# Four casting DMAs of the second layer moved from between GpSimd's sums to ahead of the first routing, and two weight pieces exchanged, in a two-layer kernel with experts

## Chip, cores and metric

One Trainium2 chip, 8 NeuronCores, one image of the batch per core; the cores exchange nothing. The metric is the device time of the slowest core in microseconds.

## What is computed

The reference, cut to what matters here: two blocks, each a spatial mixer followed by a mixture of eight experts on all 256 pixels of a core's image.

```
x = x + L0_conv(ln_c(x))        # deformable attention
t = tokens(x)
t = t + L0_ffn(ln_t(t))         # 8 experts, 2 chosen per token
x = x + L1_conv(ln_c(x))        # channel attention
t = t + L1_ffn(ln_t(t))         # 8 experts again

def ffn(x):                     # both layers
    comb = weights of the 2 chosen experts, 0 for the others   # the routing
    for e in range(8):
        h = gelu(x @ W1[e] + b1[e])        # 128 -> 512
        y = h @ W2[e] + b2[e]              # 512 -> 128
        out = out + y * comb[:, e]
```

All eight experts are computed for every pixel, and the routing enters as a factor of 0 or more.

## The kernel before

**Precision.** Each expert's matmuls are done three times in a rounded format (fp32r): high part of the weights times high part of the data, high times low, low times high (L447, L448, L449). So every weight needs a rounded copy (`wh`) and a rest (`wl` = raw minus rounded). Weights come in 16 experts (8 of layer 0, 8 of layer 1) of 512 KB, each split into two pieces of 128x512: piece 2e holds W1 of expert e, piece 2e+1 holds its W2. There are 32 pieces.

**Where the parts come from.** `raw` is a ring of six slots, filled by SyncE's queue (L319); the load of expert e waits until both pieces of expert e-6 have been split (L318). For experts 0 to 4 the rounded copy is made by ScalarE (L579). From expert 5 on it is a casting DMA that GpSimd issues and that reads the weights from HBM a second time (`weights_hi`, L954). The rest `wl` is a subtraction: on VectorE for pieces 0, 1, 2, 4, 5 (L713), on GpSimd for the other 27 (`weights_lo`, L949), in the order of the tuple `LO_POOL` (L67).

**The expert loop** (`experts(n)` on every engine). TensorE works through 17 units (15 pairs of 128-wide tiles of the hidden layer, then two single ones), four units ahead with the first matmul (`hidden`) of the second (`output`). ScalarE applies Gelu (L651) and mostly rounds (L660), VectorE makes the low part `hl` (L893). When an expert's output is complete, VectorE multiplies it by its routing weight (`weigh`, L907, into one of two buffers `prod`). GpSimd adds the products of experts 0 to 5 into `acc` (L975); between two such sums it subtracts the next pieces. VectorE adds the product of expert 6 itself (L922) and that of expert 7 into `x_moe` (L926). After L922 TensorE turns `acc` (L418), then the last product (L421), and the statistics of the next norm follow (L720).

**The order on GpSimd** is the program's order: in layer 0 the square root of the second norm (`root(1)`, L959), then the casting DMAs of `POOL_CASTS["norm1"]`, then `experts(0)`, which first waits for the routing (`comb_done`, after L863 on VectorE), and runs

```
for e in range(E - 2):
    weights_hi(POOL_CASTS_WINDOW[n][e])
    weights_lo(POOL_LO_WINDOW[n][e])
    pool.wait_ge(prod_done, n * E + e + 1)
    ...
    tt(acc[:], (resid[n] if e == 0 else acc)[:], prod[:, e % 2], ALU.add).then_inc(acc_done, 1)
```

In layer 0 the subtractions ahead of the six sums are 3, 2, 2, 2, 2 and 0; behind the last sum stands one more (`POOL_LO["acc"]`).

Of the kernel before, what the change touches and what calls it, by code (L numbers as in the profile page):

```python
# [63 lines left out]
LO_ON = ["dve" if i in LO_DVE else "pool" for i in range(PIECES)]  # L64


LO_POOL = (3, 6, 8, 7, 10, 9, 12, 11, 14, 13, 15) + tuple(range(16, 24)) + (24, 26, 25, 28, 27, 30, 29, 31)  # L67
LO_POOL = tuple(i for i in LO_POOL if LO_ON[i] == "pool")
LO_ORDER = dict(dve=LO_DVE, pool=LO_POOL)


HI_PIECES = dict(dist=2, samples=2, x1t=3, xh=1, cb=2)
LO_PIECES = dict(samples=1, kv=1, sim=1, norm1=1, resid=1)
POOL_CASTS = dict(softmax=2, norm1=5)
POOL_LO = dict(softmax=1, acc=1, norm2=2, chexp=1, norm3=2)
POOL_LO_WINDOW = ((3, 2, 2, 2, 2, 0), (3, 2, 2, 2, 0, 0))
POOL_CASTS_WINDOW = ((0, 1, 1, 1, 1, 0), (0, 0, 0, 0, 0, 0))

KEEP = dict(start=12, offsets=7, samples=4, kv=1, softmax=7, norm=7, input=2, outer=6, first=1, q=1)
LEAD = 4  # L80
# [26 lines left out]
def metaformer(nc, x, xt, params, weights_in, out):  # L107
    ctx = ExitStack()
    with ctx:
# [9 lines left out]
        def flat(a):  # L119
            return a.rearrange("p a b -> p (a b)")  # L120
# [3 lines left out]
        def col(name):  # L124
            return par[:, COL[name][0]:COL[name][1]]
# [148 lines left out]
        def w_rows(w, i):  # L274

            e = i // 2
            k = i % 2 * J
            return flat(w[e // E][:, e % E, k:k + J])

        def raw_rows(i):  # L280
            return raw[:, i // 2 % RAW, i % 2 * HID:(i % 2 + 1) * HID]

        def loaded(e):

            return w_in[e % RAW], 16 * (e // RAW + 1)
# [5 lines left out]
        def rounded(i):  # L291

            return (w_hi, turn(HI_ON, i)) if HI_ON[i] == "act" else (w_cast[i // 2 - CAST_FROM], 16)
# [15 lines left out]
        @block.sync  # L309
        def _(sp):  # L310
            sp.dma_start(xt_in[:], xt).then_inc(xt_in_done, 16)
            for e in range(2 * E):
                if e == 1:
                    sp.dma_start(x_c[:], x).then_inc(x_in, 16)
                if e >= RAW:

                    for i in (2 * (e - RAW), 2 * (e - RAW) + 1):
                        sp.wait_ge(*split_off(i))  # L318
                sp.dma_start(raw[:, e % RAW, :], weights_in[e // E, e % E]).then_inc(w_in[e % RAW], 16)  # L319
            sp.wait_ge(prod_done, E)  # L320
            sp.wait_ge(comb_t_sb, 1)
            sp.dma_start(rows, comb_t[:]).then_inc(rows_out, 16)
            sp.wait_ge(rows_out, 16)
            for (a, b), done in zip(ROW_PARTS, rows_in):
                one = rows[a:b].rearrange("(o e) x -> o (e x)", o=1)
                sp.dma_start(flat(cb[:, a:b]), one.to_broadcast([P, (b - a) * PIX])).then_inc(done, 16)
            sp.wait_ge(moe_done, 2)
            sp.dma_start(out, x_moe[1][:]).then_inc(out_done, 16)
            sp.wait_ge(out_done, 16)
# [607 lines left out]
        @block.gpsimd  # L937
        def _(pool):
            tt = nc.gpsimd.tensor_tensor
            pieces = iter(LO_ORDER["pool"])  # L940

            casts = iter(range(CAST_FROM, 2 * E))

            def weights_lo(count):

                for i in [next(pieces) for _ in range(count)]:
                    pool.wait_ge(*loaded(i // 2))
                    pool.wait_ge(*rounded(i))
                    tt(w_rows(wl, i), raw_rows(i), w_rows(wh, i).bitcast(F32), ALU.subtract).then_inc(w_lo["pool"], 1)  # L949

            def weights_hi(count):

                for e in [next(casts) for _ in range(count)]:
                    nc.gpsimd.dma_start(flat(wh[e // E][:, e % E]), weights_in[e // E, e % E])\  # L954
                        .then_inc(w_cast[e - CAST_FROM], 16)

            def root(m):
                pool.wait_ge(var_done, m + 1)
                tt(rstd[:], mv[:, :, 1], half[:], ALU.pow).then_inc(root_done, 1)  # L959

            def experts(n):

                pool.wait_ge(comb_done, n + 1)
                for e in range(E - 2):
                    weights_hi(POOL_CASTS_WINDOW[n][e])
                    weights_lo(POOL_LO_WINDOW[n][e])
                    pool.wait_ge(prod_done, n * E + e + 1)
                    if e == 0:
                        pool.wait_ge(resid_done, n + 1)
                        if n == 1:  # L970

                            pool.wait_ge(moe_done, 1)
                    else:
                        pool.wait_ge(acc_done, n * (E - 2) + e)
                    tt(acc[:], (resid[n] if e == 0 else acc)[:], prod[:, e % 2], ALU.add).then_inc(acc_done, 1)  # L975

            nc.gpsimd.memset(half[:], -0.5).then_inc(pool_const, 1)
            pool.wait_ge(pool_const, 1)
            root(0)
            pool.wait_ge(x_in, 16)  # L980
            pool.wait_ge(first_in, 16)
            pool.wait_ge(par_in, 16)
            tt(xb[:], x_c[:], col("b_out").to_broadcast([P, PIX]), ALU.add).then_inc(xb_done, 1)
            pool.wait_ge(cent_done, 1)
            weights_lo(POOL_LO["softmax"])
            weights_hi(POOL_CASTS["softmax"])
            root(1)
            weights_hi(POOL_CASTS["norm1"])
            experts(0)
            weights_lo(POOL_LO["acc"])  # L990
            root(2)
            weights_lo(POOL_LO["norm2"])
            pool.wait_ge(wde_done, 1)
            weights_lo(POOL_LO["chexp"])
            root(3)
            weights_lo(POOL_LO["norm3"])
            experts(1)


# [56 lines left out]
```

## Time and profile before

| | |
|---|---|
| median of 3 runs | 90.9 us (90.74 to 95.82) |
| profiled execution, time | 91.25 us |
| its span on the slowest core | 89.4 us (cores: 88.2 to 89.4) |
| TensorE matmul busy | 77.6 us (87%) |
| VectorE / ScalarE / GpSimd busy | 61.5 / 59.8 / 52.6 us |
| granted TensorE clock | 1.0 of full speed on the core shown |
| DMA traffic | 15.86 MB, mean 177 GB/s |

The profiled execution is one run of its own, so its 91.25 us stand beside its own span; the 1.85 us between them lie outside the first and last instruction. In the rows, times are us from the span's start on core 3; the number behind it is the length of the row's busy time. "[0.36 <-POOL acc L975]" says that the engine was idle for 0.36 us before the row, and what ended the wait. Layer 0's experts run from about 23 to 51 us, the channel attention to about 60 us, layer 1's experts from there to the end.

### The profile page before, as it was taken

How to read it: one execution, taken by the hardware profiler on the slowest of the kernel's cores; microseconds unless marked ns; L12 is line 12 of the kernel's file. 1: busy time of each engine (PE TensorE's matmuls, PEld its weight loads, DVE VectorE, ACT ScalarE, POOL GpSimd, SP SyncE). 2: the span in 40 equal slices, each digit the busy share in tenths (PEclk: the TensorE clock that was granted, in tenths of full speed). 3: DMA queues.
4: the chain of work that ended last, by engine and by line, in shares of the span. 5: the costliest groups of instructions: out<-in, count | busy, mean ns of one | idle time of the engine just before them, and what ended most of it. 6: DMA issues, size and time to landing. Idle time of an engine off the chain costs nothing.

```text
span 89.4 us, 1691 instructions; the slowest of 8 cores (88.2 to 89.4 us)
## 1 busy us (share of the span) xinstructions
PE 77.6 (87%) x550; PEld 63.9 (71%) x550; DVE 61.5 (69%) x171; ACT 59.8 (67%) x140; POOL 52.6 (59%) x60
## 2 busy tenths in 40 slices
PE   5937876989999999999998498589999989999950
PEld 2304633744799989999997446337998899999940
DVE  1053489857797736669987863556687799998790
ACT  4105697594699999999798012824998985867800
POOL 1030005376805799999999358387007999998300
PEclk9999999999999999999999999999999999999999
DMA  0989998806989999998999750600000383000001
GB/s 9 202 245 291 293 321 319 258 6 214 405 245 300 242 284 335 357 328 304 377 311 324 258 194 0 218 24 0 0 0 1 22 206 138 0 0 0 0 0 59
DMA packets 4920, 15.86 MB, mean 177 GB/s; under 512 B 552, under 2 KB 1200, under 8 KB 4912
## 3 DMA queue, kind: packets, MB, share of 16 engines
q1 hardware_dynamic: 3040, 9.58, 35.6%
q0 software_dynamic: 1584, 5.77, 20.8%
q10 hardware_dynamic: 288, 0.41, 1.9%
q8 instruction: 4, 0.07, 0.3%
q14 instruction: 4, 0.03, 0.1%
HBM read 15.62 MB, written 0.14 MB: 176 GB/s over the span
## 4 chain that ended last, share of the span: by engine, by line
PE 32%; POOL 21%; ACT 15%; issue 13%; DVE 11%; DMA 4%; POOLq 0%; DVEq 0%; ACTq 0%
POOL wl L949 13%; POOL acc L975 5%; DMA xt_in<-in_xt 4%; ACT pH L651 4%; PE pY L447 4%; PE pY L449 4%; PE pY L448 4%; PE pH L447 3%; POOL rstd L959 3%; PE pH L448 3%; PE pH L449 3%; ACT wh L579 2%; ACT hh L660 2%; DVE xn L729 2%; ACT L567 1%
## 5 line engine op out<-in xcount | busy, mean ns | idle before, releaser
L949 POOL TENSOR_TENSOR wl<-raw,wh 128x512 fp32r<-128x512 f32 x27 | 34.2, 1288 | 13.7 <-DVE comb L881 5.7
L651 ACT ACTIVATE pH<-pH,par 128x256 f32<-128x256 f32 x60 | 24.1, 452 | 4.8 <-PE pH L449 3.2
L893 DVE TENSOR_TENSOR hl<-pH,hh 128x512 fp32r<-128x512 f32 x30 | 20.3, 689 | 6.5 <-ACT hh L660 4.6
L447 PE MATMUL pY<-hh,wh 128*128 128x256 f32 x64 | 18.5, 289 | 0.6 <-DVE hl L893 0.6
L339 PE MATMUL pH<-idle 128*128 128x512 bf16 x64 | 17.7, 411 | 0.9 <-DVE idle L928 0.9
L449 PE MATMUL pY<-hl,wh 128*128 128x256 f32 x64 | 18.0, 281 | 0.0
L448 PE MATMUL pY<-hh,wl 128*128 128x256 f32 x64 | 17.8, 279 | 0.0
L447 PE MATMUL pH<-xh,wh 128*128 128x256 f32 x56 | 16.0, 286 | 0.0
L448 PE MATMUL pH<-xh,wl 128*128 128x256 f32 x56 | 15.8, 283 | 0.0
L449 PE MATMUL pH<-xl,wh 128*128 128x256 f32 x56 | 15.8, 282 | 0.0
L660 ACT ACTIVATE hh<-pH 128x512 fp32r<-128x512 f32 x20 | 12.0, 599 | 1.7
L447 PEld LDWEIGHTS pY<-hh,wh 128*128 128x128 f32 x64 | 12.1, 189 | 1.0 <-POOL wl L949 0.6
L448 PEld LDWEIGHTS pY<-hh,wl 128*128 128x128 f32 x64 | 12.1, 190 | 0.0
L449 PEld LDWEIGHTS pY<-hl,wh 128*128 128x128 f32 x64 | 12.0, 188 | 0.0
L339 PEld LDWEIGHTS pH<-idle 128*128 128x128 bf16 x64 | 6.8, 109 | 7.3 <-issue 2.2
L449 PEld LDWEIGHTS pH<-xl,wh 128*128 128x128 f32 x56 | 10.7, 190 | 0.0
L448 PEld LDWEIGHTS pH<-xh,wl 128*128 128x128 f32 x56 | 10.7, 190 | 0.0
L447 PEld LDWEIGHTS pH<-xh,wh 128*128 128x128 f32 x56 | 10.6, 189 | 0.0
L573 ACT ACTIVATE xn<-xn,rstd 128x128 f32<-128x128 f32 x4 | 1.6, 403 | 10.4 <-POOL rstd L959 10.4
L907 DVE SCALAR_TENSOR_TENSOR prod<-pY,par,cb 128x256 f32<-128x256 f32 x16 | 7.6, 478 | 1.1 <-ACT cb L645 0.9
L959 POOL TENSOR_TENSOR rstd<-mv,half 128x2 f32<-128x2 f32 x4 | 2.9, 712 | 9.0 <-DVE mv L722 9.0
L975 POOL TENSOR_TENSOR acc<-acc,prod 128x256 f32<-128x256 f32 x10 | 7.4, 740 | 1.1 <-DVE prod L907 0.8
(213 smaller groups left out, 119.2 us busy)
## 6 DMA issues: line engine op xcount, KB each, us to landing
raw<-in_weights SPq DMA_DIRECT2D x16, 512.0 KB, 7.3
wh<-in_weights POOLq DMA_DIRECT2D x11, 512.0 KB, 8.7
cb<-comb_rows SPq DMA_DIRECT2D x2, 384.0 KB, 5.1
par<-in_params ACTq DMA_DIRECT2D x1, 249.5 KB, 8.9
par<-in_params ACTq DMA_DIRECT2D x1, 152.0 KB, 4.1
xt_in<-in_xt SPq DMA_DIRECT2D x1, 128.0 KB, 3.9
x_c<-in_x SPq DMA_DIRECT2D x1, 128.0 KB, 6.0
out<-x_moe SPq DMA_DIRECT2D x1, 128.0 KB, 1.7
```

What stands on the lines that cost most here:

```text
L339: mm(pH[1][:], idle[:].to_broadcast([P, P]), idle[:].to_broadcast([P, 4 * P]), start=True, stop=True)
L447: mm(bank, hi, mh, start=first, stop=False)
L448: mm(bank, lo, mh, start=False, stop=False)
L449: return mm(bank, hi, ml, start=False, stop=last)
L579: fn(w_rows(wh, i), raw_rows(i), ACT.Copy).then_inc(w_hi, 1)
L651: last = fn(one, one, ACT.Gelu, bias=col(f"b1_{n}")[:, t:t + 1])
L660: fn(ring(hh, K), unit_bank(u), ACT.Copy).then_inc(hi_act, 1)
L893: tt(ring(hl, K), unit, ring(hh, K).bitcast(F32), ALU.subtract).then_inc(lo_done, 1)
L907: stt(prod[:, e % 2], pY[e % 2][:, 0:PIX], col(f"b2_{n}")[:, e:e + 1], cb[:, e], ALU.add, ALU.mult)\
L949: tt(w_rows(wl, i), raw_rows(i), w_rows(wh, i).bitcast(F32), ALU.subtract).then_inc(w_lo["pool"], 1)
L959: tt(rstd[:], mv[:, :, 1], half[:], ALU.pow).then_inc(root_done, 1)
L975: tt(acc[:], (resid[n] if e == 0 else acc)[:], prod[:, e % 2], ALU.add).then_inc(acc_done, 1)
```

## The change

Three lines of tables and the call that used one of them:

```diff
-LO_POOL = (3, 6, 8, 7, 10, 9, 12, 11, 14, 13, 15) + ...
+LO_POOL = (3, 6, 7, 8, 10, 9, 12, 11, 14, 13, 15) + ...
...
-POOL_CASTS = dict(softmax=2, norm1=5)
+POOL_CASTS = dict(softmax=2, norm1=9)
...
-POOL_CASTS_WINDOW = ((0, 1, 1, 1, 1, 0), (0, 0, 0, 0, 0, 0))
...
                 for e in range(E - 2):
-                    weights_hi(POOL_CASTS_WINDOW[n][e])
                     weights_lo(POOL_LO_WINDOW[n][e])
```

The casting DMAs of experts 12 to 15 (layer 1's last four) are now issued right behind those of experts 7 to 11, before the routing of layer 0. Pieces 7 and 8 change places in GpSimd's order. The numbers of lines behind the removed ones fall by one or two (L949 becomes L948, L954 becomes L953, L975 becomes L973).

GpSimd between the second norm's square root and the first sum, before; `w_hi` counts ScalarE's rounded pieces, `w_in3` and `w_in4` the arrival of experts 3 and 4 in the raw ring:

```order
L959 TENSOR_TENSOR rstd<-mv,half 128x2 [waits var_done]
L954 DMA wh0<-in_weights 128x1024
L954 DMA wh1<-in_weights 128x1024 x4
L949 TENSOR_TENSOR wl0<-raw,wh0 128x512 [waits w_hi,w_in3,comb_done]
L949 TENSOR_TENSOR wl0<-raw,wh0 128x512 [waits w_hi,w_in4]
L949 TENSOR_TENSOR wl0<-raw,wh0 128x512 [waits w_hi,w_in3]
L975 TENSOR_TENSOR acc<-resid0,prod 128x256 [waits resid_done,prod_done]
```

The same place in the changed kernel:

```order
L958 TENSOR_TENSOR rstd<-mv,half 128x2 [waits var_done]
L953 DMA wh0<-in_weights 128x1024
L953 DMA wh1<-in_weights 128x1024 x8
L948 TENSOR_TENSOR wl0<-raw,wh0 128x512 [waits w_hi,w_in3,comb_done]
L948 TENSOR_TENSOR wl0<-raw,wh0 128x512 [waits w_hi,w_in3]
L948 TENSOR_TENSOR wl0<-raw,wh0 128x512 [waits w_hi,w_in4]
L973 TENSOR_TENSOR acc<-resid0,prod 128x256 [waits resid_done,prod_done]
```

Four more DMAs stand ahead of the wait for the routing, and the piece of expert 4 comes third instead of second.

GpSimd behind the first sum of layer 0, up to the third one, before:

```order
L954 DMA wh1<-in_weights 128x1024
L949 TENSOR_TENSOR wl0<-raw,wh0 128x512 [waits w_cast5,w_in5]
L949 TENSOR_TENSOR wl0<-raw,wh0 128x512 [waits w_hi,w_in4]
L975 TENSOR_TENSOR acc<-acc,prod 128x256 [waits acc_done,prod_done]
L954 DMA wh1<-in_weights 128x1024
L949 TENSOR_TENSOR wl0<-raw,wh0 128x512 [waits w_cast6,w_in0]
L949 TENSOR_TENSOR wl0<-raw,wh0 128x512 [waits w_cast5,w_in5]
L975 TENSOR_TENSOR acc<-acc,prod 128x256 [waits acc_done,prod_done]
```

The same place in the changed kernel:

```order
L948 TENSOR_TENSOR wl0<-raw,wh0 128x512 [waits w_cast5,w_in5]
L948 TENSOR_TENSOR wl0<-raw,wh0 128x512 [waits w_hi,w_in4]
L973 TENSOR_TENSOR acc<-acc,prod 128x256 [waits acc_done,prod_done]
L948 TENSOR_TENSOR wl0<-raw,wh0 128x512 [waits w_cast6,w_in0]
L948 TENSOR_TENSOR wl0<-raw,wh0 128x512 [waits w_cast5,w_in5]
L973 TENSOR_TENSOR acc<-acc,prod 128x256 [waits acc_done,prod_done]
```

One DMA is gone ahead of each of the four pairs of subtractions (two of the four are shown). Nothing moves on the other engines.

## Rows read from the trace of the kernel before

**Rows 1.** The page's chain that ended last, shares by engine.

```profile
PE 32%; POOL 21%; ACT 15%; issue 13%; DVE 11%; DMA 4%; POOLq 0%; DVEq 0%; ACTq 0%
```

**Rows 2.** Windows: PE, PEld, DVE, ACT, POOL busy; clock; DMA share; GB/s.

```profile
24.00:33.00 9.00, 9.00 (x78) 9.00 (x78) 6.18 (x23) 8.68 (x21) 4.90 (x6) 1.00 1.06 274
...
34.00:48.80 14.80, 14.80 (x126) 14.65 (x125) 11.85 (x21) 13.70 (x32) 14.59 (x17) 1.00 1.04 334
```

**Rows 3.** Timeline of VectorE at the end of layer 0: start, length, instruction.

```profile
47.59 0.41 DVE L893 TENSOR_TENSOR hl<-pB,hh 128x256 fp32r<-128x256 f32 x1
48.02 0.48 DVE L907 SCALAR_TENSOR_TENSOR prod<-pY,par,cb 128x256 f32<-128x256 f32 x1
48.86 1.40 DVE L922 TENSOR_TENSOR acc<-acc,prod 128x256 f32<-128x256 f32 x1 [0.36 <-POOL acc L975]
50.18 0.47 DVE L907 SCALAR_TENSOR_TENSOR prod<-pY,par,cb 128x256 f32<-128x256 f32 x1
...
51.35 0.30 DVE L720 BATCH_NORM_STATS2 bns<-pA 128x6 f32<-128x128 f32 x1 [0.16 <-PE pA L421]
```

**Rows 4.** Chain that ended last, in order of time, at the same place.

```profile
48.76 1.22 POOL wl L949
```

**Rows 5.** Timeline of VectorE at the end of layer 1.

```profile
84.98 0.41 DVE L893 TENSOR_TENSOR hl<-pB,hh 128x256 fp32r<-128x256 f32 x1
85.31 0.48 DVE L907 SCALAR_TENSOR_TENSOR prod<-pY,par,cb 128x256 f32<-128x256 f32 x1
85.82 0.43 DVE L922 TENSOR_TENSOR acc<-acc,prod 128x256 f32<-128x256 f32 x1
86.29 0.48 DVE L907 SCALAR_TENSOR_TENSOR prod<-pY,par,cb 128x256 f32<-128x256 f32 x1
```

**Rows 6.** Timeline of TensorE: first matmul of expert 3, and the end of layer 0.

```profile
31.04 0.28 PE L447 MATMUL pH<-xh,wh 128*128 128x256 f32 x1
...
48.58 0.28 PE L449 MATMUL pY<-hl,wh 128*128 128x256 f32 x1
50.41 0.46 PE L418 MATMUL pA<-par,acc 128*128 128x128 f32 x2 [1.55 <-DVE acc L922]
```

**Rows 7.** Timeline of GpSimd, from the first casting DMAs to the second sum.

```profile
18.23 1.24 POOL L954 DMA_DIRECT2D wh<-in_weights  x2
...
21.50 2.69 POOL L954 DMA_DIRECT2D wh<-in_weights  x5
27.26 1.29 POOL L949 TENSOR_TENSOR wl<-raw,wh 128x512 fp32r<-128x512 f32 x1 [3.07 <-DVE comb L863]
29.58 2.54 POOL L949 TENSOR_TENSOR wl<-raw,wh 128x512 fp32r<-128x512 f32 x2 [1.03 <-ACT wh L579]
...
33.34 2.54 POOL L949 TENSOR_TENSOR wl<-raw,wh 128x512 fp32r<-128x512 f32 x2
35.83 0.74 POOL L975 TENSOR_TENSOR acc<-acc,prod 128x256 f32<-128x256 f32 x1
36.51 0.57 POOL L954 DMA_DIRECT2D wh<-in_weights  x1
```

**Rows 8.** Timeline of VectorE: the products of experts 0, 1 and 5.

```profile
30.80 0.48 DVE L907 SCALAR_TENSOR_TENSOR prod<-pY,par,cb 128x256 f32<-128x256 f32 x1 [0.46 <-ACT cb L645]
...
34.68 0.47 DVE L907 SCALAR_TENSOR_TENSOR prod<-pY,par,cb 128x256 f32<-128x256 f32 x1
...
45.43 0.47 DVE L907 SCALAR_TENSOR_TENSOR prod<-pY,par,cb 128x256 f32<-128x256 f32 x1
```

**Rows 9.** VectorE's five subtractions (L713): lengths in ns, first and last start.

```profile
L713 DVE TENSOR_TENSOR wl<-raw,wh x5: 681/682/693, 12.2 to 23.6; 128x512 fp32r<-128x512 f32 x5
```

**Rows 10.** DMA issues from 24 to 26 us: KB each, us to landing.

```profile
wh<-in_weights POOLq DMA_DIRECT2D x1, 512.0 KB, 15.2
raw<-in_weights SPq DMA_DIRECT2D x1, 512.0 KB, 10.7
```

**Rows 11.** The page's DMA issues: the casting DMAs, median us to landing.

```profile
wh<-in_weights POOLq DMA_DIRECT2D x11, 512.0 KB, 8.7
```

More of the change, by code:

```diff
@@ L64 @@
 LO_ON = ["dve" if i in LO_DVE else "pool" for i in range(PIECES)]
-LO_POOL = (3, 6, 8, 7, 10, 9, 12, 11, 14, 13, 15) + tuple(range(16, 24)) + (24, 26, 25, 28, 27, 30, 29, 31)
+LO_POOL = (3, 6, 7, 8, 10, 9, 12, 11, 14, 13, 15) + tuple(range(16, 24)) + (24, 26, 25, 28, 27, 30, 29, 31)
 LO_POOL = tuple(i for i in LO_POOL if LO_ON[i] == "pool")
```

## The prediction, made before the changed kernel was run

> **What bounds the kernel now.** I read four views, in this order.
>
> First the chain that ended last, for a suspect: it gives 21% to GpSimd, more than any engine but TensorE [rows 1]. That alone does not say that a shorter GpSimd is worth 21% of anything, so next come the windows of TensorE in layer 0. From 24 to 33 us it is busy for 9.00 of 9.00 us, from 34 to 48.8 us for 14.80 of 14.80 [rows 2]. While GpSimd subtracts and adds, TensorE is not waiting for it. Nothing that GpSimd gains there can end the expert loop earlier; TensorE's last matmul of the layer starts at 48.58 and ends at 48.86 [rows 6].
>
> Third, the hand-over behind that loop, where TensorE does wait: 1.55 us, for VectorE's L922 [rows 6]. On VectorE [rows 3] L922 first waits 0.36 us for GpSimd's last sum, then takes 1.40 us. The same instruction takes 0.43 us at the end of layer 1 [rows 5]. What differs is GpSimd: beside it in layer 0 the subtraction behind the last sum starts, at 48.76, and ends at 49.98 [rows 4]; L922 ends 0.28 us after that. So L922 sat behind this subtraction. It matters because all that follows (TensorE's turns, statistics, norm) hangs on L922.
>
> Fourth, GpSimd's own order [rows 7], for how much earlier that subtraction can be.
>
> A sentence beside it: the Trainium skill, SBUF — State Buffer, section on the two separate sides, says that a VectorE instruction with two SBUF inputs and a GpSimd instruction that reads SBUF hold the shared port pair in turn and whole. By that rule the wait is the rest of the subtraction and vanishes only when it ends before L922 starts; if the two merely shared a bandwidth, a partial overlap would be cheap. The 1.40 beside 0.43 us agrees with the rule.
>
> **The change, part by part.** (a) Four casts leave the stretch between the sums. One costs 0.57 us of GpSimd there [rows 7]: 4 x 0.57 = 2.3 us.
>
> (b) Ahead of the routing, five casts take 2.69 us from 21.50 [rows 7], 0.54 each. Nine take 4.84 and end at 26.34. GpSimd waits there for the routing until 27.26 in any case (3.07 us idle), so they cost nothing; the cover left is 0.9 us. If it were gone, the first subtraction would slip by the excess.
>
> (c) The exchange. GpSimd waits 1.03 us for ScalarE's rounding before the pair at 29.58 [rows 7], because piece 8 is rounded late and piece 7 behind it is ready. With 7 first: subtractions from 27.26 (three at 1.25 each, half of 2.49, the time from 33.34 to 35.83) end at 31.0. Piece 8 starts at 29.8, after the 29.5 at which the wait of before ended. Saved: 1.0 us.
>
> Together GpSimd has 3.3 us less to do or wait for. Now its schedule with the products as they come (0.1 us for a hand-over, as L922's start at 48.86 stands to the subtraction's at 48.76). Product 0 is complete at 30.80 + 0.48 = 31.28 [rows 8]: sum 0 at 31.4. Product 1 at 34.68 + 0.47 = 35.15: sum 1 at 35.25, since two subtractions after sum 0 are done at 34.6. From there one round is 2.49 us for two subtractions and 0.7 for the sum: 3.2 us. Sum 4 comes at 35.25 + 3 x 3.2 = 44.85 and is done at 45.6. Sum 5 needs product 5, complete at 45.43 + 0.47 = 45.90 [rows 8]: it runs from 46.0 to 46.7, and the subtraction behind it from 46.7 to 47.95. Before, it ended at 49.98.
>
> What is late next is VectorE and TensorE themselves. I take layer 1's end as the measure, where GpSimd is out of the way [rows 5]. Its product 6 starts 0.33 us after the last `hl` (84.98 to 85.31), L922 0.51 after that, lasting 0.43. In layer 0 the last `hl` starts at 47.59 [rows 3]: product 6 at 47.92, L922 at 48.43, done at 48.86 instead of 48.86 + 1.40 = 50.26. The subtraction is over at 47.95, 0.5 us ahead of L922. TensorE, free from 48.86, starts L418 0.15 us after L922's end as before: 49.0 instead of 50.41. The last product starts 0.98 after product 6, at 48.90, when TensorE's output is just complete (48.86), and ends at 49.37. That is 0.6 us ahead of the statistics, where before it was 0.7 ahead, so it should not decide. Statistics: 51.35 - 50.41 = 0.94 us after L418, so at 49.95.
>
> The gain is 50.26 - 48.86 = 1.4 us: 0.97 from L922's length and 0.43 from its start. By VectorE's products alone it is 50.18 - 48.90 = 1.28. I take 1.4. Behind the statistics the chain has the same instructions in the same order, with GpSimd idle before its square root as before, and layer 1 is only shifted.
>
> (d) The DMA side. The engines' share is full from 24 to 48.8 us [rows 2], so the 2 MB moved forward do not make traffic, but they stand beside raw loads. The raw load at 24.4 takes 10.7 us already, beside a queue whose last cast needs 15.2 [rows 10]. It brings expert 8, whose first subtraction now comes at 43.6: it may take 19 us. Experts 5 to 8 are ahead of the moved casts in their queue. Lower bound of the cost: nothing (also no gain, as nothing in layer 0 waits for a landing). Upper bound: a load that takes twice its 10.7 us, 21 us; GpSimd is then 2 us late and the subtraction again meets L922, which takes the 1.4 us back. I take nothing, since 10.7 was measured with casts queued all the time.
>
> A sentence beside that: the Trainium skill, SBUF — State Buffer, section on the two separate sides, also warns that GpSimd cannot write a DMA's descriptors while VectorE holds the shared pair, which would stretch the four casts now issued beside VectorE's routing. Here the five issues beside a VectorE subtraction with two SBUF inputs took 0.54 us each against 0.57 elsewhere [rows 7], and all five such subtractions took 681 to 693 ns, with or without casts beside them [rows 9]. By the rows (b) costs nothing; were the rule to bite, some tenths of the 0.9 us of cover would go, and the sum stays.
>
> **Sum.** 91.25 - 1.4 = 89.85 us for the profiled execution. That one stood 0.35 above the median of 90.9, so the median should come to 89.5 us, 1.5% less.
>
> **The rivals.** Overlap stays. Late loads, late products or slower subtractions hold GpSimd back so that its last subtraction still runs at 48.43. It decides once this ends over 0.5 us later than I put it; each further 0.1 us costs 0.1, until all 1.4 are lost. Time: up to 90.9. For it: the full DMA engines, and only 0.5 us in hand. Against it: 8 us in hand for the raw load, and sum 5 is set by product 5.
>
> The chain is right. GpSimd carries layer 0, and its 3.3 us come off in full: 90.9 - 3.3 = 87.6. For it: the chain's 21% [rows 1]. Against it: TensorE's full windows [rows 2] that no GpSimd time can shorten.
>
> The cast queue fills up (the slower side). If GpSimd must wait for room before it can issue a cast, it does so ahead of `comb_done`, with all of layer 0's subtractions behind. The most that the trace shows at once without a stall is seven, two from 18.23 and five more by 24.2. If seven were the limit, the fourth extra cast would wait for the fourth one issued, at about 22.0 + 8.7 = 30.7 [rows 7, 11], and GpSimd would reach piece 6 at 31.3, done at 32.6. TensorE wants it at 31.04 [rows 6], so the loop ends 1.6 to 1.7 us late; with the 1.4 still gained, 91.2. It beats the gain once piece 6 starts after 31.1, and each us beyond costs one. For it: eleven casts by 26.3 were never seen. Against: the five casts issued behind two earlier ones took 0.54 us each, those two 0.62 [rows 7].
>
> **How the numbers follow.** My forecast 0.80, overlap stays 0.09, the chain is right 0.06, the queue fills 0.05. A measurement of this kernel can tell about 2% (1.8 us) from no change. The forecast's 1.5% lies below that, within its own spread of 0.3 us. Faster by over 2%: the chain's 0.06 and 0.03 of the forecast's edge, 0.09. Slower by over 2%: 0.03 (a queue that holds GpSimd past 33 us). Within 2%: 0.88. The forecast's own range is 89.1 to 89.9; to hold 8 in 10 with part of the overlap's cases, and the scatter of a median, 88.9 to 90.7.
>
> **What would show each step.** (b) Nine casts end near 26.3 and the first subtraction still starts near 27.3. (c) No wait for ScalarE among the first three subtractions. Then sums near 31.4, 35.3 and 46.0, and GpSimd waiting for VectorE's products. (a) The subtraction behind the last sum ends before 48.4, L922 lasts 0.43 us, TensorE's wait for it falls from 1.55 to about 0.15 us. From there all is 1.4 us earlier and layer 1 lasts as long as before. I am wrong if L922 is still longer than 0.5 us, if TensorE waits for a `wl` in layer 0, or if layer 1 changes its length.

## The result and the profile after

The changed kernel takes 89.57 us (median of 10 runs, 89.27 to 90.56), the one before 90.92 us (median of 10). The ratio is 0.985, with a 95% interval of 0.981 to 0.989: 1.5% faster, which the interval separates from no change though it is less than 2%. Some executions run longer at a lower granted clock (the 95.82 us among the ten of before is one), and the ratios leave these out. Of the four cases weighed, the forecast came about.

The profiled execution took 90.13 us against 91.25, with a span of 88.3 us. These are 1.1 us less, not 1.4, because its slowest core was another one. TensorE's granted clock on core 2 averaged 0.61 of full speed (between the levels of 1.2 and 2.4 GHz) from 8.8 to 13.2 us, in the attention, and that core reached the experts 0.4 us later (23.36 us) than core 3 did before (22.95). What the change touches starts behind that. So the comparisons below count from TensorE's first expert matmul on the same core, and subtracting 0.41 us from a time of core 2 gives the frame of the rows before.

GpSimd's timeline on core 2, which answers to [rows 7]:

```profile
21.91 4.80 POOL L953 DMA_DIRECT2D wh<-in_weights  x9
27.65 3.79 POOL L948 TENSOR_TENSOR wl<-raw,wh 128x512 fp32r<-128x512 f32 x3 [0.94 <-DVE comb L862]
31.76 0.73 POOL L973 TENSOR_TENSOR acc<-resid,prod 128x256 f32<-128x256 f32 x1 [0.32 <-DVE prod L906]
32.46 2.54 POOL L948 TENSOR_TENSOR wl<-raw,wh 128x512 fp32r<-128x512 f32 x2
35.62 0.73 POOL L973 TENSOR_TENSOR acc<-acc,prod 128x256 f32<-128x256 f32 x1 [0.62 <-DVE prod L906]
...
46.38 0.74 POOL L973 TENSOR_TENSOR acc<-acc,prod 128x256 f32<-128x256 f32 x1 [0.44 <-DVE prod L906]
47.07 1.30 POOL L948 TENSOR_TENSOR wl<-raw,wh 128x512 fp32r<-128x512 f32 x1
```

The nine casts take 4.80 us and end 0.94 us before the routing is there. The three first subtractions run without the wait for ScalarE. From then on it is GpSimd that waits for VectorE's products, three times. The subtraction behind the last sum ends at 48.37, in the old frame 47.96, where it used to end at 49.98 [rows 4].

VectorE's timeline at the end of layer 0 on the same core, which answers to [rows 3]:

```profile
47.99 0.41 DVE L892 TENSOR_TENSOR hl<-pB,hh 128x256 fp32r<-128x256 f32 x1
48.32 0.47 DVE L906 SCALAR_TENSOR_TENSOR prod<-pY,par,cb 128x256 f32<-128x256 f32 x1
48.83 0.43 DVE L921 TENSOR_TENSOR acc<-acc,prod 128x256 f32<-128x256 f32 x1
49.29 0.48 DVE L906 SCALAR_TENSOR_TENSOR prod<-pY,par,cb 128x256 f32<-128x256 f32 x1
...
50.36 0.30 DVE L719 BATCH_NORM_STATS2 bns<-pA 128x6 f32<-128x128 f32 x1
```

L922 of before is L921 here. Its wait of 0.36 us is gone and it lasts 0.43 us instead of 1.40. This end of layer 0 now looks like the end of layer 1 did [rows 5]. TensorE's timeline there answers to [rows 6]:

```profile
48.98 0.28 PE L448 MATMUL pY<-hl,wh 128*128 128x256 f32 x1
49.40 0.46 PE L417 MATMUL pA<-par,acc 128*128 128x128 f32 x2
```

Its last expert matmul ends at 49.26 and the turn of `acc` follows at 49.40, after a gap of 0.14 us where there was a wait of 1.55.

The chain that ended last, by the page, answers to [rows 1]:

```profile
PE 65%; DVE 11%; POOL 7%; issue 6%; DMA 4%; ACT 4%; DVEq 0%; POOLq 0%; ACTq 0%
```

GpSimd's share fell from 21% to 7%, and the time by 1.5%.

**The measure used from here on** is the time from the start of TensorE's first expert matmul (L479, `pH<-xh,wh`) to the start of the first statistics (L720) of the third norm. Before it is 28.35 to 28.41 us over the eight cores, after it is 26.99 to 27.01: 1.4 us less on every core. From these statistics to the last `x_moe` it is 35.42 to 35.53 us before and 35.42 to 35.52 after, so layer 1 has kept its length.

On the DMA side no instruction of an engine in layer 0 waited for a transfer. The casts take far longer to land, as they queue behind each other, here those issued from 24 to 27 us, beside the one raw load of that time (answering to [rows 10]):

```profile
wh<-in_weights POOLq DMA_DIRECT2D x6, 512.0 KB, 19.4
raw<-in_weights SPq DMA_DIRECT2D x1, 512.0 KB, 9.0
```

This raw load took 9.0 us where it had taken 10.7, but it is one of sixteen: their median time to landing rose, from 5.8 to 8.3 us on core 0 for example, with the longest at 13.2 before and 12.7 after. The bytes are the same (15.86 MB). So most raw loads landed a little later in the new order, and no instruction was delayed by it.

### The profile page after: what moved, and what is told of

The parts are those of the page before. It is cut to its first block, busy times and chain, and to the rows that moved or that the text cites. A ratio compares the mean times of both kernels' runs of the same rounds, so it can differ in the third digit from the quotient of the medians.

```text
span 88.3 us, 1691 instructions; the slowest of 8 cores (86.6 to 88.3 us)
## 1 busy us (share of the span) xinstructions
PE 79.7 (90%) x550; PEld 65.0 (74%) x550; DVE 60.2 (68%) x171; ACT 59.7 (68%) x140; POOL 52.0 (59%) x60
## 2 busy tenths in 40 slices
DMA packets 4920, 15.86 MB, mean 179 GB/s; under 512 B 552, under 2 KB 1200, under 8 KB 4912
## 4 chain that ended last, share of the span: by engine, by line
PE 65%; DVE 11%; POOL 7%; issue 6%; DMA 4%; ACT 4%; DVEq 0%; POOLq 0%; ACTq 0%
PE pY L446 8%; PE pY L447 7%; PE pY L448 7%; PE pH L446 7%; PE pH L447 7%; PE pH L448 7%; PE pH L338 5%; DMA xt_in<-in_xt 4%; POOL wl L948 3%; POOL rstd L958 2%; DVE hl L892 2%; PE pB L524 1%; DVE xn L728 1%; POOL wh L953 1%; PE pA L361 1%
## 5 line engine op out<-in xcount | busy, mean ns | idle before, releaser
L948 POOL TENSOR_TENSOR wl<-raw,wh 128x512 fp32r<-128x512 f32 x27 | 34.2, 1284 | 11.6 <-DVE comb L880 5.6
L338 PE MATMUL pH<-idle 128*128 128x512 bf16 x64 | 19.3, 440 | 0.9 <-DVE idle L927 0.9
L448 PEld LDWEIGHTS pH<-xl,wh 128*128 128x128 f32 x56 | 10.7, 190 | 0.0
L973 POOL TENSOR_TENSOR acc<-acc,prod 128x256 f32<-128x256 f32 x10 | 7.4, 737 | 2.0 <-DVE prod L906 1.9
## 6 DMA issues: line engine op xcount, KB each, us to landing
wh<-in_weights POOLq DMA_DIRECT2D x11, 512.0 KB, 14.2
```

Of the source, the lines that this page charges most:

```text
L338: mm(pH[1][:], idle[:].to_broadcast([P, P]), idle[:].to_broadcast([P, 4 * P]), start=True, stop=True)
L448: return mm(bank, hi, ml, start=False, stop=last)
```

## The experiments

Four kernels took the change or the collision apart, four moved the number and the place of the early casts. For each the ratio is that of its time to the kernel before, measured beside it. The ratios' intervals, up to 0.7% to either side, are as wide as most of the differences between the variants, so it is the measure over eight cores, which differs by 0.07 us at most among the cores of one kernel, that tells the theories apart.

| kernel | L922 starts, lasts | the subtraction ends | measure, us | ratio (95%) |
|---|---|---|---|---|
| before | 25.91, 1.40 | 27.03 | 28.40 | 1 |
| after | 25.47, 0.43 | 25.01 | 27.00 | 0.985 (0.981 to 0.989) |
| casts only | 25.46, 0.42 | 25.00 | 26.99 | 0.989 (0.985 to 0.993) |
| exchange only | 25.45, 1.25 | 26.42 | 27.79 | 0.996 (0.993 to 0.998) |
| last piece later | 25.90, 0.43 | not there | 27.41 | 0.992 (0.989 to 0.996) |
| memset there | 25.89, 0.42 | memset: 26.68 | 27.41 | 0.991 (0.988 to 0.995) |
| two casts left | 25.47, 0.71 | 25.89 | 27.27 | 0.989 (0.983 to 0.994) |
| one cast left | 25.47, 0.43 | 25.31 | 27.00 | 0.985 (0.979 to 0.991) |
| eleven at once | 25.49, 0.43 | 25.03 | 27.01 | 0.984 (0.978 to 0.991) |
| before the root | 25.48, 0.43 | 25.02 | 27.00 | 0.995 (0.991 to 0.999) |

Starts and ends are us after TensorE's first expert matmul, on one core each; the other cores differ by up to 0.05 us. "The subtraction" is GpSimd's behind the last sum.

**The two parts apart: casts_only and swap_only.**

```diff
# casts_only, against the changed kernel
-LO_POOL = (3, 6, 7, 8, 10, ...
+LO_POOL = (3, 6, 8, 7, 10, ...
```

> The four casts moved, pieces 7 and 8 in the old order. Measure: from TensorE's first expert matmul to the first statistics of the third norm, 28.40 us before, 27.00 after. My theory (the last subtraction must be over before VectorE's L922 starts): sum 0 comes 0.7 us later than in the changed kernel, but sum 5 is set by product 5, so 27.0 and the whole gain of 1.4 us, ratio about 0.985. Rival (each us that GpSimd is spared counts by itself, 1.0 of 3.3 us by the exchange): 27.4, a gain of 1.0.

The measure is 26.98 to 27.00 us on all cores. On core 5, GpSimd's wait for ScalarE is back (1.02 us), the first sum comes later, and at sum 5 nothing is left of it, since that one waits 0.41 us for its product:

```profile
28.91 2.52 POOL L948 TENSOR_TENSOR wl<-raw,wh 128x512 fp32r<-128x512 f32 x2 [1.02 <-ACT wh L578]
31.39 0.74 POOL L973 TENSOR_TENSOR acc<-resid,prod 128x256 f32<-128x256 f32 x1
...
45.33 0.74 POOL L973 TENSOR_TENSOR acc<-acc,prod 128x256 f32<-128x256 f32 x1 [0.41 <-DVE prod L906]
```

Beside the moved casts the exchange brings nothing to the measure. The proportional rival (27.4) falls. The ratio came out at 0.989, and its interval only just holds the 0.985 that was expected, so it is the measure that says this.

```diff
# swap_only, against the kernel before
-LO_POOL = (3, 6, 8, 7, 10, ...
+LO_POOL = (3, 6, 7, 8, 10, ...
```

> Pieces 7 and 8 exchanged, the four casts left between the sums. My theory: one cast hides behind the wait for product 1, three delay GpSimd, the last subtraction ends about 0.9 us after L922's turn; L922 lasts near 1.3 us without a wait for the sum, and the measure is 27.9 (gain 0.5, ratio 0.994). Rival (proportional, 1.0 of 3.3 us): 28.0. Rival (the exchange does nothing, ScalarE's wait is hidden anyway): 28.4.

The measure is 27.78 to 27.82: alone, the exchange is worth 0.6 us, a little more than the 0.5 expected. The rival without any gain (28.4) falls; the proportional one (28.0) is only 0.1 us further off than the theory (27.9), so what tells them apart is where L922 starts and how long it takes. Here are the subtraction on GpSimd and then L922 on VectorE, on core 1:

```profile
48.10 1.28 POOL L949 TENSOR_TENSOR wl<-raw,wh 128x512 fp32r<-128x512 f32 x1
```

```profile
48.41 1.25 DVE L922 TENSOR_TENSOR acc<-acc,prod 128x256 f32<-128x256 f32 x1
```

L922 now starts on time, but the subtraction began 0.3 us ahead of it and ends at 49.38, and L922 ends at 49.66, 0.28 us behind. The parts are worth 1.4 and 0.6 us alone and 1.4 together: they do not add up, because each moves the same subtraction out of the same instruction's way.

**The collision by itself: last_piece_later and memset_there.** Both leave casts and pieces as before.

```diff
# last_piece_later
-POOL_LO = dict(softmax=1, acc=1, norm2=2, chexp=1, norm3=2)
+POOL_LO = dict(softmax=1, acc=0, norm2=3, chexp=1, norm3=2)
```

> The kernel before with one edit: the subtraction behind the last sum is issued after the third norm's square root instead. Casts and pieces as before, so GpSimd's sums are as late as before. My theory: L922 starts as late (0.36 us wait) but lasts 0.43 us, the measure is 27.43, gain 0.97, ratio 0.989. Rival (what counted was the lateness of the sums): no gain, 28.4. Rival (L922 is long for another reason, its buffers or queue): 28.4 with L922 still 1.4.

On the slowest core, 5:

```profile
49.39 0.43 DVE L922 TENSOR_TENSOR acc<-acc,prod 128x256 f32<-128x256 f32 x1 [0.37 <-POOL acc L975]
```

The wait for the late sum is as long as ever, the length is 0.43, the measure 27.40 to 27.42. Both rivals fall (one expected no gain, the other an L922 that stays long). It also splits the 1.4 us: 0.97 from the length of L922 and the rest from its start. And it shows that 1 us could be had by moving one subtraction, without touching a DMA.

```diff
# memset_there, on top of last_piece_later
+        filler = sem("filler")
...
-            weights_lo(POOL_LO["acc"])
+            filled = nc.gpsimd.memset(flat(wl[1][:, 1]).bitcast(F32), 0.0)
+            filled.then_inc(filler, 1)
             root(2)
+            pool.wait_ge(filler, 1)
```

> As last_piece_later, with a GpSimd instruction that only writes (a memset of 128x1024 float32 into a part of wl that is written again later) where the subtraction stood. If it is the two reads that collide, L922 lasts 0.43 us beside it, and the measure is 27.43 as in last_piece_later. Rival (any GpSimd instruction with SBUF holds VectorE): L922 lasts until the memset ends, up to 28.4 if it takes as long as the subtraction.

GpSimd and then VectorE, on core 4:

```profile
48.05 0.95 POOL L991 MEMSET wl<- 128x1024 f32 x1
```

```profile
48.21 0.43 DVE L923 TENSOR_TENSOR acc<-acc,prod 128x256 f32<-128x256 f32 x1 [0.37 <-POOL acc L976]
```

L922 (L923 here) runs from 48.21 to 48.64 wholly beside a memset that runs until 49.00, and keeps its 0.43 us. The measure is 27.37 to 27.44. This GpSimd instruction, which only writes SBUF, does not hold L922; the subtraction, which reads two tensors there, does. The Trainium skill, SBUF — State Buffer, section on who interferes with whom, says that a VectorE instruction with two SBUF inputs contends with a GpSimd instruction that reads SBUF and not with one that only writes it, and the trace agrees (0.43 us beside the memset). By the other reading, in which any GpSimd work in SBUF holds VectorE, L922 would have lasted until 0.28 us behind the memset, 1.07 us.

**How many casts must go: two_casts_left and one_cast_left.** Both have the exchange.

```diff
# two_casts_left, against the exchange alone (one_cast_left: norm1=8 and (0, 0, 0, 0, 1, 0))
-POOL_CASTS = dict(softmax=2, norm1=5)
+POOL_CASTS = dict(softmax=2, norm1=7)
-POOL_CASTS_WINDOW = ((0, 1, 1, 1, 1, 0), ...
+POOL_CASTS_WINDOW = ((0, 0, 0, 1, 1, 0), ...
```

> The changed kernel with the last two of the four casts back between the sums (ahead of sums 3 and 4). Both delay GpSimd by 1.14 us, but 0.4 us of that is what it waited for product 5. My theory: the last subtraction starts 24.6 us after TensorE's first expert matmul and ends at 25.9; L922, whose turn is at 25.47, ends 0.28 behind it at 26.2 instead of 25.90; the measure is 27.3 (before 28.4, after 27.0). Rival (half of the casts, half of their gain, by proportion): 27.5 or more.

> One cast left, ahead of sum 4. My theory: sum 5 moves by under 0.2 us, the last subtraction ends at 25.1 to 25.2, before L922's turn at 25.47: nothing is lost, measure 27.0. Rival (proportional): 27.2 to 27.3.

With two left the measure is 27.24 to 27.29 and L922 lasts 0.68 to 0.71 us, with one left 26.99 to 27.01 and 0.42 to 0.43 us. The gain by casts taken out is no straight line: the fourth brings nothing, the third 0.3 us, the first two together 0.5 (from 27.8, where all four were left). Both proportional rivals fall (27.5 or more, and 27.2 to 27.3). The casts left were always the last ones; others were not tried. On core 4 with two left, GpSimd and then VectorE:

```profile
47.41 1.30 POOL L949 TENSOR_TENSOR wl<-raw,wh 128x512 fp32r<-128x512 f32 x1
```

```profile
48.29 0.71 DVE L922 TENSOR_TENSOR acc<-acc,prod 128x256 f32<-128x256 f32 x1
```

The subtraction ends at 48.71, L922 at 49.00, 0.29 us behind. In the kernel before and in the exchange alone it was 0.28 on the cores shown.

**The slower sides: eleven_at_once and before_the_root.**

```diff
# eleven_at_once, against the changed kernel (before_the_root: softmax=6, norm1=5)
-POOL_CASTS = dict(softmax=2, norm1=9)
+POOL_CASTS = dict(softmax=0, norm1=11)
```

> The changed kernel with the two casts of experts 5 and 6 issued behind the second norm's square root as well, so that all eleven are issued in a row and stand in the queue before any has landed. If the queue has room, eleven take about 5.9 us (0.54 each), GpSimd reaches its first subtraction 0.1 to 0.3 us later than in the changed kernel, and that is hidden: measure 27.0, the time as in the changed kernel. Rival (the queue holds fewer than eleven): issues stretch to several us, TensorE waits for piece 6, the measure grows by 1 us or more. Second rival: cast 5 lands later than its subtraction wants it (9.1 us after TensorE's first expert matmul), and GpSimd waits there.

On the slowest core, 6:

```profile
22.28 6.01 POOL L953 DMA_DIRECT2D wh<-in_weights  x11
28.31 3.79 POOL L948 TENSOR_TENSOR wl<-raw,wh 128x512 fp32r<-128x512 f32 x3
```

Eleven issues in a row take 6.01 us, 0.55 each, and the longest 0.72. The quickest transfer took 6.8 us to land, so all eleven, of 512 KB each, stood in the queue when the last was issued, and no issue was stretched. The idle time ahead of the first subtraction is used up, with 0.3 us of delay behind it that is hidden. Neither rival showed: cast 5 was there in time, the measure is 26.98 to 27.01.

> The four casts one step earlier still: ahead of the second norm's square root on GpSimd instead of behind it. The cover there is the 1.35 us that GpSimd waits for VectorE's statistics. Four casts cost 4 x 0.54 = 2.2 us, so the square root starts 0.8 us late, and all behind it: VectorE waits 1.3 us for it instead of 0.45, and the kernel loses 0.8 us against the changed one (about 90.3 us, ratio to before 0.993). The measure stays 27.0. Rival (an early cast costs nothing wherever it stands): as the changed kernel, 0.985.

On core 1, at a granted clock of 1.0 of full speed, GpSimd and then VectorE:

```profile
17.96 3.37 POOL L953 DMA_DIRECT2D wh<-in_weights  x6
21.30 0.77 POOL L958 TENSOR_TENSOR rstd<-mv,half 128x2 f32<-128x2 f32 x1
```

```profile
22.10 0.41 DVE L728 TENSOR_SCALAR xn<-pB,mv,rstd 128x128 f32<-128x128 f32 x1 [1.24 <-POOL rstd L958]
```

The square root has no idle time left before it, and VectorE waits 1.24 us for it, against 0.45 in the changed kernel: 0.8 us lost, as worked out. The ratio of 0.995 is 0.9 us above the changed kernel's 0.985, and the measure stays at 26.98 to 27.02. One step earlier is too early, by what exceeds the wait that covers it. The rival, an early cast that costs nothing wherever it stands, falls.

## Why the prediction was right

**What bounds the kernel.** The chain put 21% on GpSimd, and the prediction did not take this as the price; the rival that did (87.6 us) is refuted by 89.57. GpSimd was spared 3.3 us and the kernel gained 1.4. The full windows of TensorE told that the loop itself could not end earlier, and in the trace after the loop indeed ends as late as it did: 48.86 before, 49.26 - 0.41 = 48.85 after.

**The sum.** In the old frame the sums were put at 31.4, 35.25, 44.85 and 46.0 us. They came at 31.35, 35.21, 44.78 and 45.97. The casts were to end at 26.34 and ended at 26.30; the last subtraction at 47.95, it was 47.96; L922 at 48.43, it was 48.42; the statistics at 49.95, they were at 49.95. This worked because layer 1's end had the same instructions without the collision, so each interval could be read from a row. It held on all cores, as their intervals agree within some hundredths. Not everything was met so closely: the profiled execution, put at 89.85 us, took 90.13, as its slowest core came 0.4 us later to the experts than the slowest one had before. That it would was not forecast.

**The exchange.** It was priced as 1.0 us of GpSimd, inside a sum that product 5 cuts off. What the prediction did not say is that it is then worth nothing: the kernel with the casts alone has the whole gain. It did not separate the two edits, and only the runs did.

**The reserve.** The rival in which the overlap stays was given 0.5 us of room. One cast put back used 0.3 us of it and cost nothing; two put back overran it by 0.4 and cost 0.27. Here the prediction's price was too high: by "each further 0.1 us costs 0.1" this would have been 0.4. It counted the cost from L922's turn, as if the wait vanished only when the subtraction ends before L922 starts. But L922 ends 0.28 us behind the subtraction, as the prediction itself had read, and takes 0.43 us anyway, so an overlap of up to 0.15 us should be free and 0.4 us costs 0.27. The room was thus 0.6 us and not 0.5. The end plus 0.28 us fits in three kernels. The miss did not touch the forecast, in which the two do not meet.

**The queue.** The slower rival supposed that seven casts might be the limit. Eleven are not. Where the queue's limit lies stays open.

**The issues beside VectorE.** The Trainium skill, SBUF — State Buffer, section on the two separate sides, gives its warning on descriptors for VectorE instructions in a mode that takes two ports. The prediction held against it five issues beside a subtraction with two SBUF inputs, which is another kind of instruction, so those rows did not test it. What the changed kernel shows is that nine issues beside VectorE's routing took 0.53 us each.

**The DMA side** was costed at nothing with an upper bound of the whole gain. Nothing is what it was, though not because the raw loads stayed as quick as the one that the prediction looked at: their median rose and the slack was enough. No variant tried to make a raw load late, so how much delay layer 0 would bear was not tested.

## What to carry to other kernels

When an engine is spared work, ask which single instruction of another engine meets it last, and work out the gain there. Here 3.3 us of GpSimd were worth 1.4 because one VectorE addition had sat behind one subtraction, and moving that subtraction alone gave 1 us of it. An instruction that takes three times as long as its twin elsewhere in the trace is the sign to look for, and the twin tells how long it should take.

Work that can be issued early is free up to the idle time ahead of the next wait: four DMA issues cost nothing where 3.1 us of waiting covered them, and 0.8 us where 1.35 did. What exceeds it counts only if nothing behind has slack: with eleven issues the first subtraction came 0.3 us late, and the 0.32 us that the first sum had waited for its product took that up.

## What the runs showed of the hardware

A VectorE addition of 128x256 from two SBUF tensors that starts while GpSimd subtracts from two SBUF tensors ends 0.27 to 0.29 us after GpSimd's instruction does (24 cores of three kernels), whether 0.4, 1.0 or 1.1 us of that one were left. Alone it takes 0.43 us, so it ends 0.15 us sooner than if all of it ran behind GpSimd's; whether that part is done ahead of the wait is not shown. Beside a memset of GpSimd's it takes 0.43 us.

Eleven casting DMAs of 512 KB were issued in a row at 0.55 us each, the nine of the changed kernel at 0.53. In the changed kernel the casts' median time to landing grew from 8.7 to 14.2 us (each on its slowest core), and no instruction waited for it.
